# Some columns of an indexed gather and of an indexed scatter moved row by row from SyncE and ScalarE

## The edit

Of the 392 columns of the layer 1 gather, SyncE moves the last five, and of those of the final scatter SyncE moves columns 0 to 4 and ScalarE columns 5 to 7. For each partition it loads the row numbers from SBUF into registers and issues one transfer of one row for each. The transfers count on semaphores that are idle by then, and the waits are set to the new counts.

```diff
+        g4_by_row = keyrow_in[0]
+        sp_written, act_written = (*d_stored, *keyrow_in), (*drow_in, *attr_loaded)
+        BY_SP, BY_ACT = 5, 3
+        def scatter_by_row(eng, engine, t0, n, written):
+            eng.wait_ge(row8_ready, 1)
+            eng.wait_ge(nodes_done, 1)
+            for p in range(P):
+                _, rows = nc.values_load_multi_w_load_instructions(
+                    row8_i[p:p + 1, t0:t0 + n], [engine], min_val=0, max_val=NP + EP + P - 1, ...)
+                for j, row in enumerate(rows):
+                    eng.dma_start(out[bass.ds(row, 1), :], R8[p:p + 1, t0 + j, :]).then_inc(written[p % 4], 16)
+            for s in written:
+                eng.wait_ge(s, 16 * n * P // 4)
...
# GpSimd
-                for t in range(c0 * C, c1 * C):
+                for t in range(c0 * C, min(c1 * C, T - BY_SP)):
                     gather(G4[:, t, :], x1_table, idx4_i[:, t:t + 1]).then_inc(g4_in[g], 16)
...
-                for t in range(c * C, (c + 1) * C):
+                for t in range(max(c * C, (BY_SP + BY_ACT)), (c + 1) * C):
                     scatter(out, row8_i[:, t:t + 1], R8[:, t, :]).then_inc(out_written, 16)
...
# SyncE, behind the four loads of PS
+            sp.wait_ge(idx4_ready, 1)
+            for p in range(P):
+                _, rows = nc.values_load_multi_w_load_instructions(
+                    idx4_i[p:p + 1, T - BY_SP:T], [mybir.EngineType.SP], min_val=0, max_val=NP + EP - 1, ...)
+                for j, row in enumerate(rows):
+                    sp.dma_start(G4[p:p + 1, T - BY_SP + j, :], x1_table[bass.ds(row, 1), :]).then_inc(g4_by_row, 16)
...
# SyncE and ScalarE, at their ends
+            scatter_by_row(sp, mybir.EngineType.SP, 0, BY_SP, sp_written)
...
+            scatter_by_row(act, mybir.EngineType.Activation, BY_SP, BY_ACT, act_written)
...
# VectorE, the wait of the last group
+                    if g1 < CHUNKS:
+                        dve.wait_ge(g4_in[g4_waited[0]], FULL * (g1 - g0))
+                    else:
+                        dve.wait_ge(g4_in[g4_waited[0]], FULL * (g1 - g0) - 16 * BY_SP)
+                        take(dve, g4_by_row, 16 * BY_SP * P)
```

More of the change, by code:

```diff
@@ L351, in take @@
             eng.sem_inc(s, -n)
+        def scatter_by_row(eng, engine, t0, n, written):
[3 more added lines that the diff above has]
+                _, rows = nc.values_load_multi_w_load_instructions(
+                    row8_i[p:p + 1, t0:t0 + n], [engine], min_val=0, max_val=NP + EP + P - 1,
+                    skip_runtime_bounds_check_because="dest_rows makes node rows below NP or spare rows NP + edge")
+                for j, row in enumerate(rows):
+                    eng.dma_start(out[bass.ds(row, 1), :], R8[p:p + 1, t0 + j, :]).then_inc(written[p % 4], 16)
+            for s in written:
+                eng.wait_ge(s, 16 * n * P // 4)
         def dst_unsorted(eng):
@@ L503, in _ @@
             scatter(out, fix_row[1][:, 2:3], fix[:, 0:F]).then_inc(out_written, 16)
-            pool.wait_ge(out_written, 16 * (T + 1))
+            pool.wait_ge(out_written, 16 * (T + 1 - (BY_SP + BY_ACT)))
         @block.sync
@@ L609, in _ @@
                 sp.dma_start(PS[:, q * 98:(q + 1) * 98, :], x1v[:, q * 98:(q + 1) * 98, :]).then_inc(x1_back[q], 16)
+            sp.wait_ge(idx4_ready, 1)
+            for p in range(P):
+                _, rows = nc.values_load_multi_w_load_instructions(
+                    idx4_i[p:p + 1, T - BY_SP:T], [mybir.EngineType.SP], min_val=0, max_val=NP + EP - 1,
+                    skip_runtime_bounds_check_because="codes are node rows below NP or NP + a place below EP")
+                for j, row in enumerate(rows):
+                    sp.dma_start(G4[p:p + 1, T - BY_SP + j, :], x1_table[bass.ds(row, 1), :]).then_inc(g4_by_row, 16)
             sv = x2s_table[0:EP, :].rearrange("(p t) f -> p t f", t=T)
@@ L662, in _ @@
                     sp.dma_start(node_in[b][:, :, :], nv[:, bass.ts(i * 2 + b, NC), :]).then_inc(node_loaded[b], 16)
-            sp.wait_ge(out_written, 16 * (T + 1))
+            scatter_by_row(sp, mybir.EngineType.SP, 0, BY_SP, sp_written)
+            sp.wait_ge(out_written, 16 * (T + 1 - (BY_SP + BY_ACT)))
         @block.scalar
@@ L1708, in dst_scores @@
                     g0, g1 = G4_GROUPS[g4_waited[0]]
-                    dve.wait_ge(g4_in[g4_waited[0]], FULL * (g1 - g0))
+                    if g1 < CHUNKS:
[3 more added lines that the diff above has]
+                        take(dve, g4_by_row, 16 * BY_SP * P)
                     g4_waited[0] += 1
@@ L1988, in _ @@
             dve.sem_inc(fix_ready, 1)
-            dve.wait_ge(out_written, 16 * (T + 1))
+            dve.wait_ge(out_written, 16 * (T + 1 - (BY_SP + BY_ACT)))
 _INS = ["x", "src", "dst", "edge_attr_16", "edge_weight", "L1_gnn_w", "L1_gnn_fc_w", "L1_gnn_fc_b", "L1_gnn_bias",
```

## What the kernel has to compute

```python
edge_index = jnp.stack([src, dst])
h = relu(layernorm(x)); x = x + L0(h, edge_weight, edge_index)
h = relu(layernorm(x)); x = x + L1(h, edge_index, w, fc_w, fc_b, bias)
#   L1: e = leaky_relu(a_src[src] + a_dst[dst] + fc_b); softmax over the edges of one src;
#       sum of att * hp[dst] by src, mean of 4 heads, + bias
h = relu(layernorm(x)); x = x + L2(h, edge_index, edge_attr_16, W1, b1, W2, b2)
h = relu(layernorm(x)); x = x + L3(h, src, dst)
#   L3: x[src] / sqrt(out_deg), summed by dst, / sqrt(in_deg)
return x
```

## Where the time went without the edit

| what | value |
|---|---|
| median of 3 runs | 4691.02 us (4686.94 to 4694.65) |
| the profiled execution | 4679.12 us |
| its span | 4677.3 us |
| busy: PE, VectorE, ScalarE, GpSimd | 35%, 58%, 18%, 69% |
| granted TensorE clock, mean | 0.624 |
| 1925 to 2427 us (gather): VectorE, GpSimd busy | 188.49, 387.72 us of 502 |
| DMA engines there | 10% busy, 14 GB/s |
| 4166 to 4671 us (scatter): VectorE, ScalarE, GpSimd busy | 50.46, 0.00, 377.36 us of 505 |
| DMA engines there | 6% busy, 13 GB/s |

### Its profile

The page is one execution under the profiler, slowest core; times in us unless marked ns, Lnnn a source line. Parts: engine busy times, 40 slices in busy tenths (PEclk is TensorE's granted clock), DMA queues, the critical chain, the costliest instruction groups (busy, mean ns, idle before and its releaser), DMA issues. The chain is left out here.

```text
span 4677.3 us, 43633 instructions
## 1 busy us (share of the span) xinstructions
PE 1653.5 (35%) x11155; PEld 1272.9 (27%) x11155; DVE 2692.8 (58%) x7385; ACT 836.9 (18%) x1563; POOL 3218.9 (69%) x3175
## 2 busy tenths in 40 slices
PE   6825532555555552431115454166553000000000
PEld 1212212555554552331115454144442000000000
DVE  8957764888888886852234342177775666661000
ACT  1001102333333331100001111044442111100000
POOL 0057777777777775577754777777775777767777
PEclk9967766877787786555555555556666555555555
DMA  7031141111111113201100000111111222210000
GB/s 255 15 126 26 28 147 39 40 40 40 40 43 40 40 41 112 103 14 14 15 11 18 26 25 24 26 51 53 53 53 40 59 59 59 59 33 13 13 13 12
DMA packets 152704, 224.32 MB, mean 48 GB/s; under 512 B 57562, under 2 KB 130098, under 8 KB 149938
## 3 DMA queue, kind: packets, MB, share of 16 engines
q1 hardware_dynamic: 47490, 154.53, 9.4%
q0 software_dynamic: 101008, 54.93, 6.8%
q10 hardware_dynamic: 4032, 12.85, 0.7%
HBM read 127.04 MB, written 111.09 MB: 51 GB/s over the span
## 5 line engine op out<-in xcount | busy, mean ns | idle before, releaser
L398 POOL DMA_INDIRECT XS<-x_table,idx_i x784 | 825.3, 1053 | 246.5 <-issue 243.2
L398 POOL DMA_INDIRECT got<-x_table,dst_i x392 | 384.0, 980 | 381.2 <-DMA x_table<-XS 250.2
L401 POOL DMA_INDIRECT x_table<-put,row_i x392 | 394.2, 1006 | 193.1 <-issue 123.4
L398 POOL DMA_INDIRECT XS<-x2s_table,kept x392 | 417.0, 1064 | 124.3 <-issue 124.3
L398 POOL DMA_INDIRECT got<-aug_table,src_i x392 | 403.4, 1029 | 129.9 <-issue 119.2
L401 POOL DMA_INDIRECT pay_table<-put,XS x392 | 400.9, 1023 | 119.5 <-issue 119.5
L401 POOL DMA_INDIRECT out_dram<-XS,kept x392 | 376.6, 961 | 150.0 <-issue 127.2
L915 PE MATMUL J_ps<-hot_lo,hot_hi 128*128 128x392 f16 x1584 | 363.2, 368 | 246.2 <-DVE hot_lo L1363 246.2
L947 PE MATMUL J_ps<-XS 128*128 128x196 f16 x1584 | 185.0, 281 | 439.1 <-PEq L351 438.9
L1101 DVE TENSOR_REDUCE sums<-XS 128x28 f32<-128x896 f32 (+1 forms) x113 | 108.8, 962 | 351.7 <-DMA XS<-x_table,idx_i 332.4
L947 PEld LDWEIGHTS J_ps<-XS 128*128 128x128 f16 x1584 | 156.2, 110 | 455.4 <-issue 450.1
(11 more groups left out here) (394 smaller groups left out, 4933.8 us busy)
## 6 DMA issues: line engine op xcount, KB each, us to landing
XS<-key_rows SPq DMA_DIRECT2D x99, 256.0 KB
x_table<-XS SPq DMA_DIRECT2D x1, 14112.0 KB, 36.8
aug_table<-XS SPq DMA_DIRECT2D x1, 14112.0 KB, 38.0
HD<-in_x_dram SPq DMA_DIRECT2D x2, 6272.0 KB, 21.5
x_table<-in_x_dram SPq DMA_DIRECT2D x1, 12544.0 KB, 54.2
XS<-x_table,idx_i POOLq DMA_INDIRECT x784, 2.3
XS<-x_table SPq DMA_DIRECT2D x28, 448.0 KB, 3.2
out_dram<-XS ACTq DMA_DIRECT2D x28, 448.0 KB, 2.5
```

The source lines that it names most:

```text
L398: return pool.indirect_dma_start(dest, None, table, bass.IndirectOffsetOnAxis(ap=rows, axis=0))
L401: return pool.indirect_dma_start(table, bass.IndirectOffsetOnAxis(ap=rows, axis=0), data, None)
```

## Timing with the edit

Run time stayed within half a per cent, down by 0.35%.

| | before | after |
|---|---|---|
| median of 8 runs each | 4687.52 us (4681.72 to 4694.65) | 4670.91 us (4667.20 to 4680.52) |
| ratio after / before | | 0.9965, 95% interval 0.9954 to 0.9976 |
| the profiled execution | 4679.12 us | 4680.52 us |
| its span | 4677.3 us | 4678.6 us |

The kernel is 16.6 us faster; the interval allows 11 to 22 us. The two profiled executions don't show that in their totals: the one of before is faster than its median by 8 us, the one of after is the slowest of its eight. So the traces are compared stage by stage, and the totals by the medians.

What follows compares the result with a forecast made beforehand. The prediction took GpSimd to bound both places: 5 x 1.25 = 6.3 us off the gather plus 8 x 1.264 = 10.1 us off the scatter, 16.4 us in all, from 4691.0 to 4674.6 us. It predicted 4675 us, range 4664 to 4704 us.

Steps and rivals of the forecast that it cites:

- The bound, said to be GpSimd in both places: Layer 1 gather and final scatter: both run at GpSimd's pace; VectorE idles 11.36 us before the gather's last group.
- nothing but GpSimd has work in the final scatter: Final scatter, 4166 to 4670 us: only GpSimd has work, its last instruction ends the chain; SyncE and ScalarE wait or have finished.
- The price of a column: GpSimd's time per column: about 1.25 us in the gather, 1.264 us in the scatter; 5 and 8 columns save 16.4 us.
- 6.3 us in the sum: Layer 1 gather: five columns fewer for GpSimd at 1.25 us each save 6.3 us.
- the gather's saving passes on whole: Stages behind the layer 1 gather: none is tied to a fixed time, so the 6.3 us reach the kernel's end.
- The queues, said to be done before GpSimd: Both places: SyncE with 640 rows in each and ScalarE with 384 were expected to finish before GpSimd.
- the 275 us "at most" for the rows' issue: SyncE's 640 rows in one place: five issues of at most 0.43 us per partition, 2.2 us, 275 us in all.
- what was left, 1.7 us: SyncE, per partition: about 1.7 us remain for five register loads and address sums, for which no row had a price.
- some 490 us of GpSimd: GpSimd's time for its own columns in one place, some 490 us, within which SyncE's rows must be done.
- The way to a slower time, 1 us a row: SyncE's loads and addresses cost about 1 us a row; kernel about 4940 us; chance 0.22 of slower by over 0.2%.

## Afterwards

### Why the prediction came true, and what in it was off

The change takes five columns of 128 rows from GpSimd in the layer 1 gather and eight in the final scatter, and makes the kernel 16.6 us faster (4687.52 to 4670.91 us, ratio 0.9965, interval 0.9954 to 0.9976). The main cause: GpSimd, one instruction for each column, sets the end of both stretches, and it has 13 columns fewer there, while SyncE and ScalarE move theirs in less time than GpSimd needs for the rest. With the 13 columns left out and moved by nobody, the kernel ran at 0.9966 of before (0.9954 to 0.9978), the same gain within the noise.

- **The bound, said to be GpSimd in both places.** It held. In the kernel after, GpSimd's last transfer still ends the kernel, and SyncE waits 120.7 us for it. VectorE's wait ahead of the last group of the gather became shorter, 5.10 us from 11.36 us, and is 5.00 us with nobody's rows to wait for. That nothing but GpSimd has work in the final scatter was said too strongly: VectorE works there for 50 us of the 505. It is done by 4238 us, though, and GpSimd never waits for it behind its first column.
- **The price of a column, 1.25 us in the gather and 1.264 us in the scatter, 16.4 us in all.** It held within the noise. With the gather's part alone the kernel ran at 0.9987 (0.9978 to 0.9996), 6.7 us by the medians against 6.3 us in the sum; with the scatter's alone at 0.9982 (0.9973 to 0.9991), 9.4 us against 10.1 us. These intervals, of 4 us on either side, don't tell one price from another near it: the mean column took 1.34 and 1.29 us, which would give 17.0 us. The traces are finer. The scatter is 9.4 to 10.1 us shorter in them. In the gather the last two groups begin 17.8 us apart without the change and 11.6 us with it, the 6.2 us of five columns at 1.25 us. From the first gather on, only 4.3 and 4.5 us of it are seen with the rows by hand, and 5.8 us with the columns moved by nobody. Whether the transfers by row cost the 1.3 to 1.5 us between these isn't shown: in the kernel with seven columns by hand GpSimd's first 378 gathers took 505.8 us, as long as in those with none by hand (505.1 to 505.7 us).
- **That the gather's saving passes on whole.** It held within the noise, though it wasn't visible in the profiled execution after: two untouched stages were 10.8 us longer there. With the gather's part alone the whole kernel was 6.7 us faster, and the gather of layer 2, one of the two stages, took 532.9 us against 540.0 us before and 546.8 us in the profiled execution after. Why it took longest in that one stays open.
- **The queues, said to be done before GpSimd.** They were, but in part by luck, as the register loads had no price. The issue of a row was put at up to 0.43 us, from the small transfers at the kernel's start, and takes 0.225 us; beside it stand 0.066 us of address instructions and gaps, which bring a row to 0.43 us. So the 275 us "at most" for the rows' issue (128 x 5 x 0.43) came out by coincidence. The register loads and addresses of a partition were given what was left, 1.7 us; the loads take 1.35 us in the gather for five registers, and the whole came to 3.49 us a partition. In all SyncE took 445 us. The prediction set that beside some 490 us of GpSimd, at its shortest time for a column; GpSimd took 519 us.
- **The way to a slower time, 1 us a row.** The real cost is 445 / 640 = 0.70 us a row in the gather, and 519 / 640 = 0.81 us is where SyncE would have been late; in the scatter it is 0.59 us, and 0.82 us on ScalarE, which has only 384 rows. The mechanism is real and near: with seven columns instead of five for SyncE in the gather the kernel took 4753.10 us, 1.0155 of before, with VectorE idle for 95.5 us ahead of the last group. A partition then took 4.74 us, its register load 1.77 us.

The Trainium skill, in "Runtime: NRT & Kernel Launch", "Instruction fetch mechanics", puts a TENSOR_LOAD at about 200 ns a register; the loads that this page speaks of are from HBM, those of this kernel from SBUF. This case's traces come near it for a further register (0.21 us, from five to seven in the gather). The whole instruction doesn't keep to it: it shows 0.27 us a register there, 0.16 us in SyncE's part of the scatter and 0.33 us on ScalarE.

The Trainium skill, in "DMA: Bandwidth & Descriptors", "Rules for kernel authors", says that spreading transfers over SyncE, ScalarE and GpSimd brings no bandwidth and only saves the queues' issue time. This case fits the second half: in the gather the DMA engines were 10% busy, GpSimd's instructions were the limit, and their time is what was saved. No run here tests the bandwidth.

### What to carry to other kernels

Where one queue's instructions for indexed transfers set the end of a stretch, price one of them with its gap to the next, and give other idle queues only as many rows as they can finish in the same stretch. A row by hand costs a register load, address steps and an issue, here 0.6 to 0.8 us for 128 or 144 bytes, where GpSimd moves 128 rows in 1.25 us: the gain is small, one column each, and past the balance each further column costs far more than it gave (128 rows at 0.63 us, or 80 us a column, on SyncE in the gather against GpSimd's 1.3 us). Where a gain is a few tenths of a per cent, compare stretches between traces and medians between kernels, not the totals of two profiled executions.

### What was not expected of the hardware

- One load of several registers from SBUF took different times for the same five registers: 1.353 us from the gather's index tile and 0.787 us from the scatter's, on the same queue. ScalarE needed 1.00 us for three. The two stretches differ in the tile, in what the other engines do and in the direction of the transfers; which of them matters wasn't tried. Two things seem to matter little. SyncE's loads in the scatter took 0.785 us while ScalarE's queue worked beside it and 0.796 us once that had finished. With seven columns by hand, the loads behind GpSimd's last gather took 1.782 us, against 1.769 us over the whole.
- 640 transfers of one row, issued every 0.70 us, went with 1.1 us more busy time of GpSimd's 387 gathers in one trace against another (401.6 and 400.5 us). With 896 of them its first 378 gathers took 505.8 us, against 505.1 to 505.7 us with none, so that even this is not sure to be their cost.
